# Twelve tiles of the last four ring rounds fetched row by row by ScalarE in a graph network kernel

**Profile.** One profiled execution on the slowest core, in us unless ns is written; L12 is line 12 of the kernel. 1 busy time (PEld: TensorE's weight loads), 2 busy tenths in 40 slices (PEclk: granted clock), 3 DMA queues, 4 the chain that ended last, 5 costly groups with the idle time before them and its releaser, 6 DMA issues.

```text
span 3416.4 us, 40815 instructions
## 1 busy us (share of the span) xinstructions
PE 1877.5 (55%) x7110; PEld 1324.6 (39%) x7111; DVE 918.3 (27%) x3968; ACT 408.7 (12%) x1209; POOL 1576.1 (46%) x1637
## 2 busy tenths in 40 slices
PE   0158645555456555536656545555665555654567
PEld 0045433443334343324444433433443343432345
DVE  3833312221222222212222222222222122221224
ACT  2811101010001000000100100010110010110012
POOL 6344534544454444435445444445555345443540
PEclk9978777777777777767777777777777677776779
DMA  6843433333333333323333333333333233333331
GB/s 236 265 124 99 114 84 93 102 102 99 93 100 92 95 100 105 90 80 100 104 99 107 101 89 98 96 95 102 107 108 102 79 99 105 103 96 87 100 96 50
DMA packets 372192, 358.43 MB, mean 105 GB/s; under 512 B 258336, under 2 KB 315744, under 8 KB 371968
## 3 DMA queue, kind: packets, MB, share of 16 engines
q0 software_dynamic: 78192, 213.62, 21.8%
q1 hardware_dynamic: 237184, 90.49, 10.6%
q10 hardware_dynamic: 56592, 51.54, 4.9%
HBM read 328.99 MB, written 26.48 MB: 104 GB/s over the span
## 4 chain that ended last, share of the span: by engine, by line
SPq 55%; issue 34%; another core or an unknown queue 4%; PE 3%; DVE 2%; ACT 2%; DMA 0%; DVEq 0%; ACTq 0%
SPq L430 43%; SPq L426 6%; SPq L364 4%; SPq L363 1%; ACT ring L854 1%; PE acc_banks L709 1%; DVE x_stats L1141 1%; ACT xs L854 1%; SPq L415 0%; PE z_bank L541 0%; PE agg_bank L553 0%; PE y_bank L541 0%; PE agg_bank L563 0%; DMA ring<-x 0%
## 5 line engine op out<-in xcount | busy, mean ns | idle before, releaser
L478 POOL DMA_INDIRECT ring<-h_table,src_all x1541 | 1488.4, 966 | 1666.7 <-PE acc_banks L709 1192.4
L709 PE MATMUL acc_banks<-ring,onehot 128*128 128x320 f32 x3274 | 991.9, 462 | 352.5 <-DMA ring<-h_table 324.6
L709 PEld LDWEIGHTS acc_banks<-ring,onehot 128*128 128x128 f32 x3274 | 667.2, 207 | 652.2 <-issue 430.1
L1273 DVE TENSOR_SCALAR onehot<-iota,dst_rel 128x128 f32<-128x128 f32 x1664 | 366.9, 296 | 840.4 <-PE acc_banks L709 602.1
L929 DVE SCALAR_TENSOR_TENSOR visit_rows<-agg_bank,h_in 128x256 f32<-128x256 f32 x98 | 41.6, 425 | 1434.9 <-remote 811.5
L771 ACT ACTIVATE uT<-z_bank,fp 128x128 f32<-128x128 f32 x196 | 79.3, 455 | 2477.3 <-remote 1399.6
L541 PE MATMUL y_bank<-u,wl 128*128 128x128 f32 x784 | 153.6, 304 | 297.1 <-issue 296.8
L547 PE MATMUL z_bank<-ident,z 128*128 128x128 f32 x196 | 42.6, 302 | 460.4 <-DMA ring<-h_table 454.5
L541 PE MATMUL z_bank<-uT,wl 128*128 128x128 f32 x784 | 168.6, 384 | 220.7 <-ACT uT L771 220.7
L541 PEld LDWEIGHTS z_bank<-uT,wl 128*128 128x128 f32 x784 | 148.9, 283 | 271.8 <-ACT uT L771 271.8
L541 PEld LDWEIGHTS y_bank<-u,wl 128*128 128x128 f32 x784 | 132.7, 216 | 284.0 <-issue 277.6
(11 more groups left out here) (180 smaller groups left out, 1227.2 us busy)
## 6 DMA issues: line engine op xcount, KB each, us to landing
ring<-h_table SPq DMA_DIRECT2D x4096, 1.0 KB
ring<-edges SPq DMA_DIRECT2D x205, 256.0 KB
ring<-h_table,src_all POOLq DMA_INDIRECT x1541
h_in<-h_table ACTq DMA_DIRECT2D x98, 128.0 KB
visit_rows<-h_table ACTq DMA_DIRECT2D x98, 128.0 KB
visit_rows<-x ACTq DMA_DIRECT2D x98, 128.0 KB
out<-o ACTq DMA_DIRECT2D x93, 128.0 KB
xs<-x SPq DMA_DIRECT2D x10, 896.0 KB
```

Of the source, the lines that this page charges most:

```text
L478: nc.gpsimd.indirect_dma_start(out=ring[:, k * G + j, 0:D], out_offset=None, in_=rows, in_offset=bass.IndirectOffsetOnAxis(ap=src_all[:, g ...
L709: return nc.tensor.matmul(acc_of(at), onehot[:, hot + j, :], rhs[:, slot * G + j, :], start=False, stop=True, skip_group_check=True)
L1273: op = nc.vector.tensor_scalar(onehot[:, ((k + AHEAD) % OG) * G + j, :], iota[:, :], dst_rel[:, bass.ds((g + AHEAD) * G + j, 1)], None, AL ...
```

**Old kernel.**

- time, median of 3 runs: 3439.37 us (3424.83 to 3462.76)
- the profiled execution: 3417.77 us, its span 3416.4 us
- TensorE busy: 1877.5 us (55%)
- GpSimd busy: 1576.1 us (46%)
- VectorE busy: 918.3 us (27%)
- ScalarE busy: 408.7 us (12%)
- chain that ended last, SyncE's DMA issues (SPq): 55% of the span, 43% at L430, 6% at L426
- chain, issue: 34% of the span

**Computes.**

```python
h = jnp.maximum(_layernorm(x, axis=-1), 0.0)                 # 12500 nodes x 256
# the graph layer, with nodes = h, senders = src, receivers = dst (sorted by dst)
msg_in = jnp.concatenate([nodes[senders], edges], axis=-1)    # 212500 edges x (256 + 64)
agg = jax.ops.segment_sum(msg_in @ W_message, receivers, num_segments=total_nodes)
h = _layer_norm(jax.nn.relu(agg) + nodes, ln_aggr_scale, ln_aggr_bias)
nodes_out = _relu_mlp_skip(h, [mlp_W0, mlp_W1, mlp_W2], [mlp_b0, mlp_b1, mlp_b2])
nodes_new = _layer_norm(nodes + nodes_out, ln_out_scale, ln_out_bias)
return x + nodes_new
```

**Patch.** In the last four rounds, the first tile of twelve groups (three in each round) is no longer gathered by GpSimd. ScalarE fetches the rows of these tiles, one DMA of one row each, into a staging area in SBUF: 24 rows in each of the visits 11 to 74, placed behind the square root and the three block loads and ahead of the wait for the transpose. One visit earlier it writes the addresses out of `src_bytes` into a table that it can load registers from. VectorE waits once, ahead of the last four rounds, until all 1,536 rows have landed, and copies one staged tile into its ring slot in each of twelve groups. The gather that follows counts 32 on its semaphore instead of 16. A path for inputs that the plan of the visits doesn't fit (`early_end > 1`, and the loops "later") is written too; with these inputs it isn't taken.

```diff
+BY_SLOT = 4
+COPY_ROUNDS = 4
+COPIED = (1, 3, 5)
+ACT_FIRST = 11
+ACT_ROWS = 24
...
+    COPY_FROM = ROUNDS - COPY_ROUNDS
+    ACT_TILES = COPY_ROUNDS * len(COPIED)
+    ACT_VISITS = ACT_TILES * P // ACT_ROWS
+    ACT_END = ACT_FIRST + ACT_VISITS
+
+    def by_act(g):
+        return g >= COPY_FROM * RG + AHEAD and (g - AHEAD) % RG in COPIED
...
+        act_rows = xs_flat[:, 0:ACT_TILES * D].rearrange("p (t d) -> p t d", d=D)
+        act_table = blk[0:1, 0:ACT_TILES * P].bitcast(I32)
...
-            def gather(g, k, rows, semaphores, count=G):
-                for j in range(count):
+            def gather(g, k, rows, semaphores, count=G, first=0):
+                for j in range(first, count):
                     nc.gpsimd.indirect_dma_start(
                         out=ring[:, k * G + j, 0:D], out_offset=None, in_=rows,
                         in_offset=bass.IndirectOffsetOnAxis(ap=src_all[:, g, j:j + 1], axis=0),
-                    ).then_inc(semaphores[j // PT], 16)
+                    ).then_inc(semaphores[j // PT], 16 * (1 + first) if j == first else 16)
...
-                gather(g, k, h_table, landed(k), ENDS if g == NG - 1 else G - 1 if by_row else G)
+                gather(g, k, h_table, landed(k), ENDS if g == NG - 1 else G - 1 if by_row else G,
+                       1 if by_act(g) else 0)
...
-        def act_visit(act, n, sel, load_at, late_at, store):
+        def act_visit(act, n, sel, load_at, late_at, store, meanwhile=None):
...
             act.dma_start(x_late[:, :], x_blocks[:, bass.ds(late_at, 1), :].rearrange("p b d -> p (b d)")).then_inc(late_in, 16)
+            if meanwhile is not None:
+                meanwhile()
             act.wait_ge(zT_done, n + 1)
...
+            def copy_addresses(landed):
+                act.wait_ge(src_bytes_ready, 1)
+                for t in range(ACT_TILES):
+                    act.dma_start(act_table[:, t * P:(t + 1) * P], src_bytes[:, SP_TILES + t:SP_TILES + t + 1],
+                                  allow_slow_non_contiguous=True).then_inc(landed, 16)
+
+            row_regs = registers(nc.scalar, ACT_ROWS)
+            h_bytes = h_table.rearrange("r d -> (r d)").bitcast(U8)
+
+            def load_rows(first):
+                nc.scalar.load(row_regs, act_table[:, first:first + ACT_ROWS])
+                for q in range(ACT_ROWS):
+                    at = bass.RuntimeValue.of_register_unchecked(row_regs[q], min_val=0, max_val=(NB * P - 1) * ROW)
+                    t, lane_at = divmod(first + q, P)
+                    act.dma_start(act_rows[lane_at:lane_at + 1, t, :].bitcast(U8),
+                                  h_bytes[bass.ds(at, ROW)].rearrange("(a n) -> a n", a=1)
+                                  ).then_inc(act_rows_in, 16)
...
-            with nc.scalar.Fori(LAG, NB - 1) as n:
+
+            def visits(first, end):
+                with nc.scalar.Fori(first, end) as n:
+                    sel = numbers(nc.scalar, sel_reg, visit_sel, n, 1)[0]
+                    act_visit(act, n, sel, n - 1, n - 4, row(n - LAG))
+
+            visits(LAG, ACT_FIRST - 1)
+            for n in range(ACT_FIRST - 1, ACT_END):
+                def meanwhile():
+                    if n == ACT_FIRST - 1:
+                        copy_addresses(act_table_in)
+                        return
+                    if n == ACT_FIRST:
+                        act.wait_ge(act_table_in, 16 * ACT_TILES)
+                        act.wait_ge(group_free, RG + FIRST)
+                    load_rows((n - ACT_FIRST) * ACT_ROWS)
                 sel = numbers(nc.scalar, sel_reg, visit_sel, n, 1)[0]
-                act_visit(act, n, sel, n - 1, n - 4, row(n - LAG))
+                act_visit(act, n, sel, n - 1, n - 4, row(n - LAG), meanwhile)
+            visits(ACT_END, NB - 1)
...
                 dve.wait_ge(group_free, p * NG + g + 1 + AHEAD + RG - OG)
+                if copies and k in COPIED:
+                    slot = (k + AHEAD - FIRST) % RG
+                    n = (i - COPY_FROM) * len(COPIED) + COPIED.index(k)
+                    nc.vector.tensor_copy(ring[:, slot * G, 0:D],
+                                          act_rows[:, bass.ds(n, 1), :].rearrange("p a d -> p (a d)")
+                                          )
...
-            with nc.Fori(0, ROUNDS, engines=[mybir.EngineType.DVE], hint_back_edge=True) as i:
+            with nc.Fori(0, COPY_FROM, engines=[mybir.EngineType.DVE], hint_back_edge=True) as i:
                 for k in range(RG):
                     group(0, i, k)
+            dve.wait_ge(act_rows_in, 16 * P * ACT_TILES)
+            with nc.Fori(COPY_FROM, ROUNDS, engines=[mybir.EngineType.DVE], hint_back_edge=True) as i:
+                for k in range(RG):
+                    group(0, i, k, copies=True)
```

More of the change, by code:

```diff
@@ L68, in build @@
     SP_AT = {h % RG: h for h in range(LOOP) if by_sp(h)}
+    COPY_FROM = ROUNDS - COPY_ROUNDS
[4 more added lines that the diff above has]
+        return g >= COPY_FROM * RG + AHEAD and (g - AHEAD) % RG in COPIED
+    PAIRED = ROUNDS - 2 * BY_SLOT
     UNITS = []
@@ L145, in build @@
         late_rows = xs_flat[0:1, RAW_EG * G * F:RAW_EG * G * F + (LOOPS - EARLY) * len(SP_AT) * P].bitcast(I32)
-        src_bytes = sb("src_bytes", [P, SP_TILES], I32)
+        src_bytes = sb("src_bytes", [P, SP_TILES + ACT_TILES], I32)
+        act_rows = xs_flat[:, 0:ACT_TILES * D].rearrange("p (t d) -> p t d", d=D)
+        act_table = blk[0:1, 0:ACT_TILES * P].bitcast(I32)
         def staged(n):
@@ L187, in build @@
         narrow = sb("narrow", [P, 1])
+        in_time = sb("in_time", [P, 1])
         ok = sb("ok", [P, 1])
@@ L288, in build @@
         rows_in = [sem(f"rows_in{c}") for c in range(2)]
+        act_table_in = sem("act_table_in")
+        early_table_in = sem("early_table_in")
+        act_rows_in = sem("act_rows_in")
         gathered = [sem(f"gathered{q}") for q in range(RG * PAIRS)]
@@ L292, in build @@
         extra_edges_in = [sem(f"extra_edges_in{e}") for e in range(EG)]
+        slot_gathered = [raw_in[0:RG], raw_in[RG:RAWS] + extra_in + [sem(f"slot_gathered{k}") for k in range(RG - RAW_EG - PAIRS)]]
+        slot_gathered_first = [[16 * G] * RG, [16 * G] * RAW_EG + [16 * PT * (EG - RAW_EG)] * PAIRS + [0] * (RG - RAW_EG - PAIRS)]
         group_free = sem("group_free")
@@ L528, in _ @@
                         pool.wait_ge(group_free, freed)
-                        gather(g, g % RG, h_table, landed(g % RG))
+                        k, late_round = g % RG, g // RG - PAIRED
+                        gather(g, k, h_table, landed(k) if late_round < 0 else [slot_gathered[late_round // BY_SLOT][k]] * PAIRS)
                 nc.gpsimd.nop()
@@ L654, in group @@
             def group(p, i, k, fetched, tiles=G):
-                offset = {"raw": 0, "extra": RG, "middle": FIRST, "tail": FIRST + MID * RG, "later": 0}[fetched]
+                offset = {"raw": 0, "extra": RG, "middle": FIRST, "tail": FIRST + MID * RG, "later": 0, "later0": 0, "later1": 0}[fetched]
                 g = i * (LOOP if fetched == "middle" else RG) + k + offset
@@ L688, in rows_of @@
                         return
+                    if fetched in ("later0", "later1"):
+                        a = int(fetched[-1])
+                        if j == 0:
+                            pe.wait_ge(slot_gathered[a][slot], slot_gathered_first[a][slot] + ((p - 1) * BY_SLOT + i - PAIRED - a * BY_SLOT + 1) * (16 * G))
+                        return
                     pair = slot * PAIRS + j // PT
@@ L704, in rows_of @@
                             short += LOOPS
-                        pe.wait_ge(gathered[pair], uses * (16 * PT) - short * 16)
+                        filled = (p - 1) * PAIRED + i + 1 + MID + (1 if k < TAIL else 0) if fetched == "later" else uses
+                        pe.wait_ge(gathered[pair], filled * (16 * PT) - short * 16)
                 def tile(j):
@@ L763, in _ @@
                     end_pass(p - 1)
-                    with nc.tensor.Fori(0, ROUNDS) as i:
+                    with nc.tensor.Fori(0, PAIRED) as i:
                         for k in range(RG):
                             group(p, i, k, "later")
+                    for a in range(2):
+                        with nc.tensor.Fori(PAIRED + a * BY_SLOT, PAIRED + (a + 1) * BY_SLOT) as i:
+                            for k in range(RG):
+                                group(p, i, k, f"later{a}")
                 pe_end(pe, close_pass)
@@ L902, in row @@
                 return out_blocks[:, bass.ds(b, 1), :].rearrange("p b d -> p (b d)")
+            def copy_addresses(landed):
[13 more added lines that the diff above has]
+                                  ).then_inc(act_rows_in, 16)
+            early_reg = nc.scalar.alloc_register("early")
+            nc.scalar.load([early_reg], whole[0:1, 3:4])
+            nc.scalar.reg_alu(early_reg, early_reg, 1, ALU.max)
+            early_end = nc.scalar.snap(early_reg, min_val=1, max_val=2)
```

(38 more changed lines are left out.)

**Outcome.** Slower: a run takes 1.3% more time than it did.

| | before | after |
|---|---|---|
| median of 10 runs each | 3442.52 us | 3488.13 us |
| profiled execution | 3417.77 us, span 3416.4 us | 3465.88 us, span 3464.5 us |

The ratio of after to before is 1.0126, with a 95% interval of 1.0092 to 1.0161: the change made the kernel about 1.3% slower, some 43 us.

A forecast was written before the change was run, and what follows sets the result against it. SyncE's row-by-row issuing was taken to bound the kernel, slowed by GpSimd's gathers: 3439 - 9 (fewer gathers) + 2 (row-stream collisions) = 3432 us, 8 times in 10 between 3412 and 3495 us.

The forecast's parts named there:

- SyncE sets the end, GpSimd doesn't: Where the change acts, SyncE's row-by-row fetching of one tile in 48 bounds; GpSimd waits 1192.4 us for ring slots.
- SyncE needs 0.32 us a row with GpSimd idle and 0.80 us with GpSimd gathering: SyncE's issuing: 32 rows took 10.24 us without a gather, 25.70 us while GpSimd made 15.
- Twelve gathers fewer save 9 us: GpSimd loses 15 us of gathers; SyncE's 19 rows in that time take 6 us instead, removing about 9 us.
- The collisions of the two row streams cost 2 us: SyncE and ScalarE both issuing row DMAs: an allowance of 2 us added to the path.
- The prediction's case for slower: ScalarE's issues hold up SyncE's while GpSimd is free; 307 rows cost 98 us, 3528 us; over 1% slower: 0.30.
- A late ScalarE is absorbed: ScalarE's visits: batches of 8 to 19 us against 22.66 us idle; TensorE's row waits should absorb delays of some us.
- VectorE has room for the copies: Twelve copies on VectorE, about 0.4 us each, come to 5 us, where it has room.

**Why the prediction was wrong.**

The prediction was 3432 us, a small gain; measured were 3488 us, slower by 1.26%. The main cause: ScalarE's row fetches are 3,072 additional instructions of its sequencer, and while GpSimd gathers, instructions of SyncE and ScalarE are held again and again for 0.7 us (they take 0.03 or 0.23 us otherwise) and go in turns, so that SyncE, which sets the end, loses turns to ScalarE. Without the fetches and their register loads, with all else kept, the kernel took 0.9919 of the time before, with them 1.0126: they cost 71 us. With the fetches replaced by as many register instructions and 64 row DMAs (one a visit) it took 1.0198; with the same bytes in 72 DMAs, 0.9917. It is not the bytes of the rows, and not their DMAs as such, but the number of instructions.

Step by step:

- **SyncE sets the end, GpSimd doesn't.** Right, before and after: SyncE's row issues are 42% of the chain after, and GpSimd's wait for slots grew from 1192.4 to 1257.0 us.
- **SyncE needs 0.32 us a row with GpSimd idle and 0.80 us with GpSimd gathering.** The first holds (median 0.32 us for the 1,501 rows of the kernel before that were issued well after a gather). The second was a mean over a batch that held both regimes. Where SyncE is slow, a row takes 0.76 us (median) when no other engine is held, and 1.44 us when VectorE is held too; with both VectorE and ScalarE held, which came with ScalarE's rows, it takes 2.14 us. An average over a batch hid the turns.
- **Twelve gathers fewer save 9 us.** Direction right, size too small. The last five SyncE tiles took 16.2 us less, and putting the gathers back (and taking the copies out) cost 19 us, though the intervals of those two ratios overlap.
- **The collisions of the two row streams cost 2 us.** This is the step that failed: the term measured 71 us. The 2 us were an allowance that no row priced. The prediction asked whether ScalarE had room for the rows in its own schedule, and not what they take from SyncE. ScalarE's DMAs near 3000 to 3004.7 us of the kernel before, beside which SyncE kept its 0.32 us a row, lie where GpSimd made no gather. The prediction's case for slower, 98 us, had the right pair of engines but the wrong place: it charged ScalarE for the time in which GpSimd is idle, where SyncE in fact kept 0.32 us a row (median of 1,634 rows of the changed kernel). The cost falls where GpSimd gathers.
- **A late ScalarE is absorbed.** Mostly right. Batches of rows took 20.1 us on average and 19 of the 64 took longer than the gap of 22.66 us; with ScalarE kept busy for 19.5 us a visit without fetching, the kernel took 0.9964 of the time before, 15 and 24 us more than the two measurements with neither.
- **VectorE has room for the copies.** Right: twelve copies of 288 ns.

"DMA: Bandwidth & Descriptors" in the Trainium skill, section "Issuing engines are not separate DMA queues", says that starting DMAs on several engines at once saves only the sequencer's time to start them, usually small beside the DMA. By that rule the second issuer should at least have gained the time of the issues. Here the trace agrees only with GpSimd idle; with GpSimd gathering, the issue time (0.7 us a turn) made the chain and wasn't saved but shared.

"Runtime: NRT & Kernel Launch" in the Trainium skill, section "Instruction fetch mechanics", says that long code is streamed in blocks at a cost that is mostly hidden. The trace agrees as far as it goes: instruction packets on queue 14 rose from 109 to 255, and the kernel that kept the written-out visits (228 packets) but not the fetches was faster than before.

Open: without fetches the gain was 28 us by one measurement and 36 us by the other, more than the 16 to 19 us of the twelve gathers. The written-out visits also took ScalarE's sequencer instructions in the trace from 1,621 to 988, which fits the cause, but that wasn't tested by itself.

Open too is whether the instructions cost by being issued or by being brought in from memory. Every kernel with 3,072 additional instructions had them written out, none ran them from a loop, and these kernels also have more instruction packets on queue 14 (255 with the rows, 256 with the register instructions, against 228 without rows and 229 with one DMA a visit). Against it speaks that the step from 109 to 228 packets cost nothing that shows, and that 27 packets stand beside 634 ScalarE instructions of 0.6 to 0.76 us between the starts of SyncE's 3rd and 25th tile. But in the kernel before, where ScalarE's visits are a loop, none of its sequencer instructions in that stretch was held that long.

**What to carry to other kernels.**

Work given to an idle engine isn't free when its instructions are many and tiny: count instructions of all sequencers, not busy time, where a sequencer's issuing makes the chain that ended last and GpSimd gathers. Before moving row-wise DMAs to a second engine, look at what one issue costs while GpSimd gathers, instruction by instruction; a mean over a batch mixes two regimes. Neighbouring rows that can be had with one DMA cost nothing here, and each of the twelve gathers taken from GpSimd was worth about 1.35 us (16.2 us in all), more than the 0.75 us predicted.

**What the runs showed of the hardware.**

- While GpSimd makes indirect gathers, sequencer instructions of SyncE, ScalarE and VectorE are often held for about 0.70 us: a register move of 29 ns took 699 to 727 ns, a row's DMA of 228 ns up to 0.72 us. Not each is: in the kernel before 862 of 6,291 instructions of SyncE between the starts of its 3rd and 25th tile took 0.6 to 0.76 us, and none of ScalarE's; at 2978.01 us a DMA of ScalarE took its usual 0.40 us while one of SyncE took 0.71 us. The slow regime can outlast the gathers: in the kernel before the last gather of a group was busy from 2972.37 to 2973.32 us, and SyncE's rows were back at 0.32 us from 2975 us on.
- In that regime SyncE and ScalarE alternate. A row took 0.71 us on SyncE alone and 1.45 us with ScalarE issuing; over 22 tiles the medians were 0.75 us with no other engine held, 1.44 us with ScalarE, 2.14 us with ScalarE and VectorE. With GpSimd idle both ran at full rate side by side.
- What the sequencers share there wasn't found. The runs exclude the bytes and the DMAs of ScalarE's rows, as 48 register instructions a visit do the same.
